# Eight-head graph attention over edges on one Trainium2 core: look-ups of the next chunk put among the sums of this one, one-hot products in batches of two steps on alternating banks, 12 of 64 steps by products

## The chip, the core and the metric

One core of a Trainium2 chip runs the whole kernel: TensorE (PE in the rows; its weight loads are PEld), VectorE (DVE), ScalarE (ACT), GpSimd (POOL) and SyncE (SP), which issues loads. The metric is the device time of one execution in microseconds (us). Lower is better. Lines such as L2122 are lines of the kernel before.

## What is computed

The reference runs four graph layers over 3125 nodes with 128 features and 53125 edges sorted by destination. The change touches one part, the first half of the last layer: attention with eight heads of eight channels.

```python
h = (x @ W).reshape(n, heads, out_ch)              # heads = 8, out_ch = 8
a_src = jnp.einsum('nhc,hc->nh', h, att_src)
a_dst = jnp.einsum('nhc,hc->nh', h, att_dst)
logits = jax.nn.leaky_relu(a_src[src] + a_dst[dst], NEG_SLOPE)
m = jax.ops.segment_max(logits, dst, num_segments=n)
e = jnp.exp(logits - m[dst])
denom = jax.ops.segment_sum(e, dst, num_segments=n)
alpha = e / denom[dst]
msgs = h[src] * alpha[:, :, None]
out = jax.ops.segment_sum(msgs, dst, num_segments=n)
```

## The kernel before

The layers before (two convolutions, a two-head layer, a gated network of five rounds) and the dense second half of the last layer are not touched. `edge_attend` (L1592) calls `edge_chunks` (L1614), which does the edges.

**Steps and chunks.** The sorted edges are cut into 440 steps of 128 edges, one edge per partition, such that all edges of a step end in one tile of 128 nodes. The steps go in seven chunks (`CHUNKS`: six of 64, one of 56). For each step the kernel needs the rows of the 128 source nodes: 64 features and 8 logit terms (`ROWS` = 72).

**Rows of the sources, two ways.** Most steps of a chunk are fetched by GpSimd with one indirect gather each (L1726) from a table in memory. `rows` has two halves that chunks take in turn, so GpSimd waits with the gather of chunk c until the sums of chunk c - 2 are over (semaphore `summed`, signalled by TensorE). The last `DRAWN[c]` steps of a chunk (4 in the first, 8 in the others) are made by products: VectorE compares the source numbers with a tile's node numbers (`find`, L1755, 512 columns: four steps at once, 25 tiles), TensorE multiplies the one-hot columns with the table, kept in three bfloat16 parts, over 25 tiles (`pull`, L2032, four products per tile into banks 6 and 7, after opening products with zeros, L2027), VectorE adds the three parts (`draw`, L1766). These products are placed between the steps of the sums of the chunk before; the ring `one` holds 12 comparisons.

**Look-ups.** The term of the destination node is also found with one-hot columns: VectorE compares places with the partition number (`compare`, L1737), TensorE multiplies with a window of the node table whose offset it loads into registers (`look_up`, L2016; four products for a group of four steps, into banks 5 to 7 in turn), VectorE adds the parts (`add`, L1744). `due` says how many groups must be ready for a chunk: 60 for the first, ten more for each that follows, 110 in all. They stand ahead of the chunk that needs them, after the sums of the chunk before.

**The softmax chain of a chunk.** Logits (L1849), transposes on TensorE (`line_up`, L2042), running maxima along rows on VectorE (L1863), three small products that carry maxima from step to step (`ends_of`, L2053; `carries_of`, L2059; `hold`, L2084), running maxima again (L1892), transposes back (`peaks_of`, L2066), logits less their maxima (L1905 to L1912), exponentials on ScalarE, weights times features on VectorE in two halves (L1919).

**Sums.** TensorE adds each step into the node tile that it belongs to (`sums`, L2094): a product of a one-hot matrix, float32, with the step's 81 columns (L2122) at an address loaded into registers, one load for four steps. In the second half of a chunk, steps without one-hot products get a filler (`keep_busy`, L1504). ScalarE makes the one-hot matrices of the next chunk (L1971) as the sums set them free, and copies the sums of the chunk out at its end (`take`, L1942).

The order on each engine is the order of the calls in its block. On TensorE the loop over chunks is

```python
look_ups(c); line_up(c); node_of(c); ends_of(c); carries_of(c); hold(c); peaks_of(c); sums(c)
```

Of the kernel before, what the change touches and what calls it, by code (L numbers as in the profile page):

```python
# [29 lines left out]
P = 128  # L30
# [21 lines left out]
DRAWN = (4, 8, 8, 8, 8, 8, 8)  # L52
NSRC = NP // 2 - 32
RING = 12
PRING = 6
HRING_T = 3
# [448 lines left out]
class Kernel:  # L505
# [1108 lines left out]
    def edge_chunks(self, ps, table, acc, ad, high, tab, spare_g, spare_t):  # L1614
# [18 lines left out]
        src_wide = self.sb("edge_src_wide", [P, 2, EG * P], F16, st)  # L1633
        one = self.sb("edge_one", [P, RING, EG * P], F16, st)
# [23 lines left out]
        src_in = [nc.alloc_semaphore(f"edge_src_in{b}") for b in range(2)]  # L1658
# [10 lines left out]
        product = lambda g: ps[:, 5 + g % 3, 0:EG * 3 * HEADS]  # L1669
# [24 lines left out]
        with nc.Block() as block:  # L1694
            @block.sync
            def _(e):
                def sources(c):

                    for m in of_chunk[c]:
                        if m >= 2:  # L1700
                            e.wait_ge(ones, (m - 1) * NT)
                        at = (first_step[c] + batches[m][1]) * P
                        e.dma_start(src_wide[:, m % 2, :], self.src_scratch[at:at + EG * P].partition_broadcast(P)).then_inc(src_in[m % 2], 16)
# [10 lines left out]
                sources(0)  # L1714
                for c in range(end + 1):
                    places(due[c - 1] if c else 0, due[c])
                    sources(c + 1)
# [13 lines left out]
            def _(e):  # L1731
# [14 lines left out]
                def find(share):  # L1746

                    for m, lo, hi in share:
                        if lo == 0:
                            e.wait_ge(src_in[m % 2], 16 * (m // 2) + 16)  # L1750
                        for t in range(lo, hi):
                            n = m * NT + t
                            if n >= RING:
                                e.wait_ge(pulled, n - RING + 1)
                            e.tensor_scalar(one[:, n % RING, :], src_wide[:, m % 2, :], self.tile_ids[:, t:t + 1], None,  # L1755
                                            ALU.is_equal).then_inc(ones, 1)
# [73 lines left out]
                for m in of_chunk[0]:  # L1830
                    find([(m, 0, NT)])
                    draw(m)
# [1645 lines left out]
```

## Time and profile before

| what | value |
|---|---|
| median of 3 runs | 3666.12 us (3659.57 to 3672.3) |
| the profiled execution | 3664.48 us, its span 3662.7 us |
| busy PE, PEld, DVE, ACT, POOL | 77%, 59%, 49%, 38%, 25% of the span |
| mean granted TensorE clock | 0.868 |
| stage on edges, first comparison to last copy of sums | 2411.0 to 3346.5 us |
| gathers L1726 | 388, 947 ns in the median, POOL waits 352.0 us for the sums ahead of five of them |
| products L2032, sums L2122 | 1300 and 880 matmuls |

In the rows a matmul's time is its passage through the array; several overlap, so the pace is read from start to start. A wait stands in square brackets behind a row, as the idle time of the engine ahead of it and what ended it; `issue` is time for which the profile shows no releaser. PEclk is the granted share of the full clock of 2.4 GHz.

### The profile page before, as it was taken

To read this page: it belongs to the slowest core of one execution; us is meant where nothing else is said; L and a number is where in the kernel's file an instruction comes from. 1 tells how busy PE (TensorE), PEld (TensorE's weight loads), DVE (VectorE), ACT (ScalarE), POOL (GpSimd) and SP (SyncE) were. 2 spreads that over 40 slices of the span, in tenths; PEclk is the share of its full clock that TensorE was granted. 3 is DMA by queue.
4 is the path that set the end of the run, shared out by engine and by line. 5 is a ranking of instruction groups with operands and counts; after the bars stand their busy time and mean duration, and the time that the engine had idled before them with its cause. 6 is when DMAs were issued, how large, how long until landed. Compare 5 with 4: busy or idle time off the path is not lost. (4 is left out here: it accounts for less than half of the span.)

```text
span 3662.7 us, 44598 instructions
## 1 busy us (share of the span) xinstructions
PE 2817.9 (77%) x15308; PEld 2171.1 (59%) x15308; DVE 1789.1 (49%) x4329; ACT 1377.5 (38%) x2653; POOL 903.5 (25%) x734
## 2 busy tenths in 40 slices
PE   3878888999979999999999999930534414435998
PEld 1446765777757788788788788420334314435675
DVE  6998659999766312212212211420524323334995
ACT  2673246999952211111111111310433213312797
POOL 6010250000025222222222222056052354330000
PEclk8999998999989999999999999955566656666899
DMA  3435440001033222122122220111311011101200
GB/s 112 153 112 177 160 189 37 37 37 41 1 148 148 99 81 86 63 81 86 63 81 86 86 81 32 48 39 25 90 37 30 15 40 35 22 13 68 121 32 18
DMA packets 90231, 266.52 MB, mean 73 GB/s; under 512 B 22048, under 2 KB 70007, under 8 KB 80311
## 3 DMA queue, kind: packets, MB, share of 16 engines
q1 hardware_dynamic: 74783, 238.32, 17.8%
q0 software_dynamic: 15232, 25.35, 3.2%
q8 instruction: 132, 2.16, 0.2%
q14 instruction: 84, 0.69, 0.1%
HBM read 232.33 MB, written 31.29 MB: 72 GB/s over the span
## 5 line engine op out<-in xcount | busy, mean ns | idle before, releaser
L3201 PE MATMUL psum<-gate_stream,parts 128*128 128x384 f32 (+1 forms) x3600 | 669.0, 344 | 8.7 <-ACT x L3241 4.4
L3201 PEld LDWEIGHTS psum<-gate_stream,parts 128*128 128x128 f32 x3600 | 631.3, 189 | 25.8 <-issue 6.1
L3306 POOL CAST gate_stream<-gate_adj 128x1920 fp32r<-128x1920 f16 (+1 forms) x200 | 372.2, 1869 | 838.6 <-PE psum L3201 828.0
L2555 PE MATMUL psum<-gat_h,gat_pair 128*128 128x129 f32 (+1 forms) x3750 | 543.6, 290 | 17.5 <-DVE gat_pair L2359 15.8
L2555 PEld LDWEIGHTS psum<-gat_h,gat_pair 128*128 128x128 f32 (+1 forms) x3750 | 459.0, 191 | 128.9 <-DVE gat_pair L2359 66.2
L1726 POOL DMA_INDIRECT edge_rows<-edge_table,src_idx x388 | 371.3, 957 | 528.0 <-PE psum L2122 352.0
L3340 DVE SCALAR_TENSOR_TENSOR gate_work<-psum,bhh,gate_work 128x384 f32<-128x384 f32 (+1 forms) x80 | 50.1, 627 | 778.2 <-PE psum L3148 762.3
L2359 DVE SCALAR_TENSOR_TENSOR gat_pair<-gat_above,gat_adj 128x512 f32<-128x512 f32 (+3 forms) x525 | 329.2, 627 | 74.8 <-PE psum L2555 36.4
L2459 ACT ACTIVATE psum<-gat_ad_rows,gat_as 128x512 f32<-128x512 f32 (+3 forms) x525 | 336.0, 640 | 16.8
L2468 ACT ACTIVATE gat_above<-psum,gat_as 128x512 f32<-128x512 f32 (+3 forms) x525 | 325.5, 620 | 41.3 <-PE psum L2543 39.0
L2314 DVE SCALAR_TENSOR_TENSOR gat_acc<-gat_adj,gat_q,gat_acc 128x512 f32<-128x512 f16 (+3 forms) x497 | 331.9, 685 | 0.0
L3241 ACT COPY x<-psum 128x384 f32<-128x384 f32 (+1 forms) x72 | 31.9, 490 | 527.3 <-PE psum L3201 527.3
L2032 PE MATMUL psum<-edge_parts,edge_one 128*128 128x216 bf16 x1300 | 185.6, 266 | 57.9 <-issue 57.9
L1013 PE MATMUL psum<-count_hot,count_low 128*128 128x400 f16 x611 | 171.8, 383 | 68.3 <-DVE count_hot L934 36.2
L2122 PE MATMUL psum<-edge_rows,edge_hot 128*128 128x81 f32 x880 | 165.6, 292 | 63.3 <-issue 58.5
L2122 PEld LDWEIGHTS psum<-edge_rows,edge_hot 128*128 128x128 f32 x880 | 144.8, 217 | 67.4 <-issue 66.0
L1013 PEld LDWEIGHTS psum<-count_hot,count_low 128*128 128x128 f16 x611 | 87.5, 144 | 155.2 <-issue 132.9
L934 DVE TENSOR_SCALAR count_hot<-iota_hot,keyt 128x400 f16<-128x400 f16 x611 | 170.3, 345 | 14.8 <-issue 10.6
L1971 ACT ACTIVATE edge_hot<-iota,edge_minus 128x128 f32<-128x128 f32 x440 | 132.2, 391 | 113.7 <-PE psum L2122 113.7
L2032 PEld LDWEIGHTS psum<-edge_parts,edge_one 128*128 128x128 f16 x1300 | 132.6, 111 | 70.5 <-issue 65.8
L3269 ACT ACTIVATE gate_work<-psum,brz 128x384 f32<-128x384 f32 (+1 forms) x80 | 47.1, 589 | 331.6 <-PE psum L3161 331.6
L2543 PE MATMUL psum<-gat_r_rows,gat_pick 6*128 6x512 bf16 (+7 forms) x525 | 152.2, 359 | 8.0 <-ACT psum L2459 6.5
(517 smaller groups left out, 3822.7 us busy)
## 6 DMA issues: line engine op xcount, KB each, us to landing
gate_adj<-adj SPq DMA_DIRECT2D x35, 2400.0 KB, 8.2
gat_adj<-adj SPq DMA_DIRECT2D x8, 3200.0 KB, 10.4
gcn_adj<-adj SPq DMA_DIRECT2D x10, 2400.0 KB, 8.6
adj<-count_stage SPq DMA_DIRECT2D x196, 100.0 KB
edge_place_wide<-row_scratch SPq DMA_DIRECT2D x110, 128.0 KB
gate_adj<-adj SPq DMA_DIRECT2D x5, 2800.0 KB, 9.2
gcn_adj<-adj SPq DMA_DIRECT2D x2, 3200.0 KB, 10.2
edge_rows<-edge_table,src_idx POOLq DMA_INDIRECT x388
```

The source lines that it names most:

```text
L934: e.tensor_scalar(hot[:, j % HRING, :], iota_hot[:], keyt[:, j:j + 1], None, ALU.is_equal).then_inc(hots, 1)
L1013: e.matmul(flat[:, bass.ds(at[j % RL], ROW)], low[:, j // LS % LRING, :, j % LS], hot[:, j % HRING, :], start=False, stop=False, skip_grou ...
L1726: e.indirect_dma_start(out=row(c)[:, s, 0:ROWS], out_offset=None, in_=table, in_offset=bass.IndirectOffsetOnAxis(ap=self.src_idx[:, k:k + ...
L2032: mm = e.matmul(ps[:, 6 + s // 2, (s % 2) * 3 * ROWS:(s % 2 + 1) * 3 * ROWS], one[:, (m * NT + t) % RING, s * P:(s + 1) * P], parts[:, t]. ...
L2122: mm = e.matmul(flat[:, bass.ds(to[k % 4], SUMS)], hot[:, s, :], row(c)[:, s, :], start=False, stop=False, skip_group_check=True)
L2314: e.scalar_tensor_tensor(on, of, q[:, hi, h:h + 1], on, ALU.min, ALU.max).then_inc(most, 1)
L2359: e.scalar_tensor_tensor(on(pair, g % 2), on(above, g % 3), 1e30, cols[:, u % ring, 0:width(u) // W, hi * W:(hi + 1) * W], ALU.min, ALU.mu ...
L2459: e.activation(ps[:, 4 + g % 3, 0:up - lo], ad_rows[:, h, lo:up], ACT.Relu, bias=as8[:, hi, h:h + 1], scale=1.0 - NEG).then_inc(relus, 1)
L2468: e.activation(above[:, g % 3, 0:width(u)], ps[:, 4 + g % 3, 0:width(u)], ACT.Exp, bias=as2[:, hi, h:h + 1]).then_inc(exps, 1)
L2555: mm = e.matmul(ps[0:p, b, a:a + D + 1], pair[:, g % 2, i * P:i * P + p], h1[:, hi, h, :], start=hi == 0 and i % 3 == 0, stop=hi == NT - 1 ...
L3201: mm = e.matmul(ps[:, f, 0:hi - lo], parts[:, t, m, f, :], stream[:, (NGG * i + t // GG) % GR, 0:windows(i), t % GG * W:(t % GG + 1) * W], ...
L3306: e.tensor_copy(stream[:, n % GR, 0:windows(i), :], cols[:, i % 2, 0:windows(i), g * GW:(g + 1) * GW]).then_inc(widened, 1)
```

## The change

- `DRAWN` goes from (4, 8, 8, 8, 8, 8, 8) to (4, 12, 12, 12, 12, 12, 10): fewer steps are gathered, more made by products.
- A batch of products is two steps (`SG`) instead of four: 256 columns per comparison, two products per tile, one bank (6 or 7 in turn) with one opening product, so that a batch waits for the batch before the last to be drawn. The ring `one` holds 24 comparisons, there are four buffers of source numbers.
- The look-ups of chunk c + 1 move from ahead of that chunk into the second half of the sums of chunk c, one each 2.9 steps, with their products in bank 5 alone; VectorE's comparisons and adds for them are put between the comparisons of the one-hot products (`beside_sums`). The 60 look-ups of the first chunk stay where they were.
- The pace of products per step is set by `pull_step`: 150 tiles over 58 steps instead of one tile a step. Fillers are left in the last chunk alone.
- The offsets of the first four sums are loaded ahead of the wait for the weights, and SyncE's loads are ordered by the new need.

```diff
-DRAWN = (4, 8, 8, 8, 8, 8, 8)
+DRAWN = (4, 12, 12, 12, 12, 12, 10)
-RING = 12
+RING = 24
+SG = 2
+SRING = 4
+BEHIND = 12
...
-        batches = [(c, s) for c in range(end + 1) for s in range(by_pool[c], size[c], EG)]
+        batches = [(c, s) for c in range(end + 1) for s in range(by_pool[c], size[c], SG)]
+        product = lambda g: ps[:, 5 + g % 3 if g < due[0] else 5, 0:EG * 3 * HEADS]
+
+        def pull_step(c, j):
+            total = NT * len(of_chunk[c + 1])
+            return 4 + j * (size[c] - 6) // max(total, size[c] - 6)
+
+        def look_step(c, i):
+            return size[c] // 2 + 2 + i * (size[c] - size[c] // 2 - 3) // (due[c + 1] - due[c])
...
+                def beside_sums(c):
+
+                    ahead, looks = of_chunk[c + 1], due[c + 1] - due[c]
+                    total = NT * len(ahead)
+                    adds = [next(j for j in range(total) if pull_step(c, j) >= look_step(c, i)) + BEHIND for i in range(looks)]
+                    for j in range(total):
+                        find(ahead[j // NT], j % NT)
+                        if j >= NT and j % NT == BEHIND:
+                            draw(ahead[j // NT - 1])
+                        if j == RING:
+                            for i in range(min(HRING_T, looks)):
+                                compare(due[c] + i)
+                        for i in range(adds.count(j)):
+                            g = due[c] + adds.index(j) + i
+                            add(g)
+                            if g + HRING_T < due[c + 1]:
+                                compare(g + HRING_T)
...
+                def pull(m, t):
+
+                    bank = ps[:, 6 + m % 2, 0:SG * 3 * ROWS]
+                    if t == 0:
+                        if m >= 2:
+                            e.wait_ge(drawn, m - 1)
+                        e.matmul(bank, zero[:, 0:P], zero[:, 0:SG * 3 * ROWS], start=True, stop=False, skip_group_check=True)
+                    e.wait_ge(ones, m * NT + t + 1)
+                    for s in range(SG):
+                        mm = e.matmul(bank[:, s * 3 * ROWS:(s + 1) * 3 * ROWS], one[:, (m * NT + t) % RING, s * P:(s + 1) * P],
+                                      parts[:, t].rearrange("p n w -> p (n w)"), start=False, stop=t == NT - 1,
+                                      skip_group_check=True)
+                    mm.then_inc(pulled, 1)
...
+                        for j, at in enumerate(pulls_at):
+                            if at == s:
+                                pull(ahead[j // NT], j % NT)
+                        if s == half and looks:
+                            of = offsets(due[c], 1, 0)
+                        if s in looks_at:
+                            i = looks_at.index(s)
+                            if i + 1 < looks:
+                                then = offsets(due[c] + i + 1, 1, (i + 1) % 2)
+                            look_up(due[c] + i, of)
+                            of = then
+                        if c == end and half <= s < size[c] - 1:
+                            self.keep_busy(e, ps[:, 6, :], 1)
...
                 for c in range(end + 1):
-                    look_ups(c)
+                    if c == 0:
+                        look_ups()
                     line_up(c)
```

TensorE before, the end of the first chunk's sums and what follows (edge_rows are sums, busy a filler, edge_tab look-ups):

```order
L2122 MATMUL psum<-edge_rows,edge_hot 128x81
L1504 MATMUL psum<-busy 128x256
L2122 ISA
L2122 MATMUL psum<-edge_rows,edge_hot 128x81
L2007 TENSOR_LOAD edge_tab_r
L2008 ISA
L2007 TENSOR_LOAD edge_tab_r
L2008 ISA
L2016 ISA
L2016 MATMUL psum<-edge_tab,edge_hot_t 128x24
```

The forty look-up products of the second chunk stand here, between the sums and the transposes L2042 of the logits. TensorE with the change, the same place (L2148 are sums, L2061 one-hot products, L2048 look-ups, L2070 the transposes):

```order
L2061 MATMUL psum<-edge_parts,edge_one 128x216 x6
L2048 ISA
L2048 MATMUL psum<-edge_tab,edge_hot_t 128x24
...
L2148 ISA
L2148 MATMUL psum<-edge_rows,edge_hot 128x81
L2061 MATMUL psum<-edge_parts,edge_one 128x216 x4
L2148 ISA
L2148 MATMUL psum<-edge_rows,edge_hot 128x81
L2148 ISA
L2148 MATMUL psum<-edge_rows,edge_hot 128x81
L2070 MATMUL psum<-ident,g_855 128x128 x4
```

The last look-up now stands ahead of the last three sums, and the transposes follow the sums at once. VectorE before, from the weights of the first chunk (L1919) on (edge_one are comparisons for the one-hot products, edge_hot_t for the look-ups, edge_on_dst their adds):

```order
L1919 TENSOR_TENSOR edge_rows<-edge_rows,psum 128x32x64 x2
L1755 TENSOR_SCALAR edge_one<-edge_src_wide,tile_ids 128x512 x37
L1766 TENSOR_REDUCE edge_rows<-psum 128x2x72 x2
L1755 TENSOR_SCALAR edge_one<-edge_src_wide,tile_ids 128x512 x13
L1766 TENSOR_REDUCE edge_rows<-psum 128x2x72 x2
L1737 TENSOR_SCALAR edge_hot_t<-edge_place_wide,pidx 128x512 x3
L1744 TENSOR_REDUCE edge_on_dst<-psum 128x32
```

And with the change:

```order
L1956 TENSOR_TENSOR edge_rows<-edge_rows,psum 128x32x64 x2
L1769 TENSOR_SCALAR edge_one<-edge_src_wide,tile_ids 128x256 x25
L1753 TENSOR_SCALAR edge_hot_t<-edge_place_wide,pidx 128x512 x3
L1769 TENSOR_SCALAR edge_one<-edge_src_wide,tile_ids 128x256 x13
L1779 TENSOR_REDUCE edge_rows<-psum 128x2x72
L1769 TENSOR_SCALAR edge_one<-edge_src_wide,tile_ids 128x256 x25
L1779 TENSOR_REDUCE edge_rows<-psum 128x2x72
L1769 TENSOR_SCALAR edge_one<-edge_src_wide,tile_ids 128x256 x25
L1779 TENSOR_REDUCE edge_rows<-psum 128x2x72
L1769 TENSOR_SCALAR edge_one<-edge_src_wide,tile_ids 128x256 x3
L1760 TENSOR_REDUCE edge_on_dst<-psum 128x32
L1753 TENSOR_SCALAR edge_hot_t<-edge_place_wide,pidx 128x512
```

The first comparisons for the look-ups and their adds stand among the comparisons for the products, and a batch is drawn 13 comparisons into the next.

## Rows read from the trace of the kernel before

**Rows 1.** Timeline of ScalarE, copies of sums: start us, us, line, tile [wait].
```profile
2685.35 1.78 ACT L1942 COPY ht<-psum 128x1944 f32<-128x1944 f32 x1 [0.62 <-PE psum L2122]
...
3182.47 1.78 ACT L1942 COPY ht<-psum 128x1944 f32<-128x1944 f32 x1 [0.62 <-PE psum L2122]
...
3302.24 1.78 ACT L1942 COPY ht<-psum 128x1944 f32<-128x1944 f32 x1 [0.62 <-PE psum L2122]
...
3344.74 1.78 ACT L1942 COPY ht<-psum 128x1944 f32<-128x1944 f32 x1 [26.75 <-PE psum L2122]
```
**Rows 2.** Timeline of GpSimd, first and last gather of turn 1.
```profile
2685.59 0.95 POOL L1726 DMA_INDIRECT edge_rows<-edge_table,src_idx  x1 [135.50 <-PE psum L2122]
...
2754.45 0.95 POOL L1726 DMA_INDIRECT edge_rows<-edge_table,src_idx  x1 [0.30 <-issue]
```
**Rows 3.** Timeline of VectorE in turn 1, three of its waits.
```profile
2734.75 0.26 DVE L1744 TENSOR_REDUCE edge_on_dst<-psum 128x32 f32<-128x96 f32 x1 [10.24 <-remote]
...
2745.95 0.42 DVE L1863 TENSOR_TENSOR_SCAN ht<-edge_cut,psum 128x128 f32<-128x128 bf16 x1 [8.87 <-DMA gcn_adj<-adj]
...
2755.12 0.33 DVE L1881 TENSOR_TENSOR_SCAN edge_carry<-rows_start,edge_carry,psum 8x64 f32<-8x64 f32 x1 [6.13 <-remote]
```
**Rows 4.** Timeline of VectorE and TensorE, last chunk: first logits, first sums.
```profile
3301.53 0.62 DVE L1849 TENSOR_TENSOR g<-edge_rows,edge_floor 128x448 f32<-128x448 f32 x1
...
3320.98 1.35 PE L2122 MATMUL psum<-edge_rows,edge_hot 128*128 128x81 f32 x5 [6.82 <-issue]
```
**Rows 5.** Timeline at the stage's start: a product, the last gather, the first reduction.
```profile
2466.35 0.34 PE L2032 MATMUL psum<-edge_parts,edge_one 128*128 128x216 bf16 x1 [2.46 <-issue]
...
2549.15 0.94 POOL L1726 DMA_INDIRECT edge_rows<-edge_table,src_idx  x1 [0.30 <-issue]
...
2567.17 1.12 DVE L1766 TENSOR_REDUCE edge_rows<-psum 128x144 f32<-128x432 f32 x2 [124.24 <-remote]
```
**Rows 6.** Timeline of TensorE in the sums of the second chunk, at full pace.
```profile
2780.98 0.36 PE L2122 MATMUL psum<-edge_rows,edge_hot 128*128 128x81 f32 x2
2781.18 0.53 PE L2032 MATMUL psum<-edge_parts,edge_one 128*128 128x216 bf16 x4
2781.55 0.36 PE L2122 MATMUL psum<-edge_rows,edge_hot 128*128 128x81 f32 x2
```
**Rows 7.** Timeline of TensorE early in turn 1, two look-ups.
```profile
2688.57 1.13 PE L2016 MATMUL psum<-edge_tab,edge_hot_t 128*128 x8 [0.90 <-issue]
```
**Rows 8.** Windows: stretch, us, busy PE, PEld, DVE, ACT, POOL, granted clock, DMA, GB/s.
```profile
2774.00:2786.00 12.00, 11.89 (x89) 10.98 (x90) 8.78 (x25) 0.62 (x3) 0.00 (x0) 0.75 0.00 1
2786.00:2798.00 12.00, 11.39 (x118) 11.07 (x116) 7.30 (x21) 10.38 (x31) 0.00 (x0) 1.00 0.00 1
```
**Rows 9.** Lines L934 and L1755 (duration ns min/median/max), timeline of VectorE.
```profile
L934 DVE TENSOR_SCALAR count_hot<-iota_hot,keyt x611: 301/321/8367, 36.2 to 313.7; 128x400 f16<-128x400 f16 x153
...
L1755 DVE TENSOR_SCALAR edge_one<-edge_src_wide,tile_ids x325: 333/353/549, 2411.0 to 3293.4; 128x512 f16<-128x512 f16 x163
...
2775.43 3.22 DVE L1755 TENSOR_SCALAR edge_one<-edge_src_wide,tile_ids 128x512 f16<-128x512 f16 x12
```
**Rows 10.** Timeline of VectorE and GpSimd at the stage's start.
```profile
2407.13 2.03 DVE L1819 TENSOR_TENSOR ht<-ht,edge_parts 128x1800 f32<-128x1800 f32 x1 [0.89 <-ACT edge_parts L1954]
2407.72 2.26 POOL L1726 DMA_INDIRECT edge_rows<-edge_table,src_idx  x1 [0.30 <-issue]
2411.00 5.60 DVE L1755 TENSOR_SCALAR edge_one<-edge_src_wide,tile_ids 128x512 f16<-128x512 f16 x18
2411.54 0.95 POOL L1726 DMA_INDIRECT edge_rows<-edge_table,src_idx  x1 [0.30 <-issue]
```
**Rows 11.** Timeline: transposes back in turn 1; last gather and subtraction after them in turn 2.
```profile
2765.85 1.11 PE L2066 MATMUL psum<-ident,ht 128*128 128x128 f32 x4 [9.01 <-DVE ht L1901]
...
2881.14 0.95 POOL L1726 DMA_INDIRECT edge_rows<-edge_table,src_idx  x1 [0.30 <-issue]
...
2888.83 0.69 DVE L1905 TENSOR_TENSOR g<-psum,edge_on_dst 128x512 f32<-128x512 f32 x1 [8.84 <-DMA gcn_vec<-L_gnn_b]
```

More of the change, by code:

```diff
@@ L1712, in places @@
                             place_in[g % PRING], 16)
[L1714 to L1717, printed above, removed]
+                sources(of_chunk[0])
+                places(0, due[0])
+                for c in range(end):
+                    soon = min(due[c + 1], due[c] + PRING)
+                    sources(of_chunk[c + 1][0:SRING])
+                    places(due[c], soon)
+                    sources(of_chunk[c + 1][SRING:])
+                    places(soon, due[c + 1])
             @block.gpsimd
@@ L1830, in _ @@
                 for m in of_chunk[0]:
-                    find([(m, 0, NT)])
+                    for t in range(NT):
+                        find(m, t)
                     draw(m)
@@ L1922, in _ @@
                             fix_held(c)
-                    ahead = of_chunk[c + 1]
-                    if ahead:
-                        find([(ahead[0], 0, NT)])
-                    for m, then in zip(ahead, ahead[1:]):
-                        find([(then, 0, RING)])
-                        draw(m)
-                        find([(then, RING, NT)])
-                    if ahead:
-                        draw(ahead[-1])
+                    if c < end:
+                        beside_sums(c)
                 join_most()
@@ L2094, in sums @@
                 def sums(c):
-                    drawing = len(of_chunk[c + 1])
-                    slots = NT * drawing + 3 * (drawing - 1)
-                    pulls_at = {}
-                    for i, m in enumerate(of_chunk[c + 1]):
-                        for t in range(NT):
-                            s = 4 + (t + (NT + 3) * i) * (size[c] - 6) // max(slots, size[c] - 6)
-                            pulls_at.setdefault(s, []).append((m, t, t + 1))
-                    assert all(s < size[c] - 1 for s in pulls_at)
-                    e.wait_ge(marks, 3 * c + 2)
-                    e.wait_ge(filled, c + 1)
+                    ahead, looks = of_chunk[c + 1], due[min(c + 1, end)] - due[c]
+                    pulls_at = [pull_step(c, j) for j in range(NT * len(ahead))]
+                    looks_at = [look_step(c, i) for i in range(looks)]
+                    assert all(s < size[c] - 1 for s in pulls_at + looks_at)
+                    e.load(out_regs, out_r[0:1, first_step[c]:first_step[c] + 4])
+                    to = [e.snap(r, min_val=0, max_val=4 * 512) for r in out_regs]
                     if c:
@@ L2125, in sums, with look_ups @@
                             mm.then_inc(summed, 1)
-                        pulls = pulls_at.get(s, [])
-                        pull(pulls)
-                        if not pulls and half <= s < size[c] - 1:
-                            self.keep_busy(e, ps[:, 5, :], 1)
-                def look_ups(c):
-                    lo = due[c - 1] if c else 0
-                    pairs = [(g, min(2, due[c] - g)) for g in range(lo, due[c], 2)]
-                    ahead = offsets(*pairs[0], 0) if pairs else None
+                        for j, at in enumerate(pulls_at):
[11 more added lines that the diff above has]
+                            self.keep_busy(e, ps[:, 6, :], 1)
+                def look_ups():
+                    pairs = [(g, min(2, due[0] - g)) for g in range(0, due[0], 2)]
+                    ahead = offsets(*pairs[0], 0)
                     for m, (g, n) in enumerate(pairs):
@@ L2147, in _ @@
                 for m in of_chunk[0]:
-                    pull([(m, 0, NT)])
+                    for t in range(NT):
+                        pull(m, t)
                 e.wait_ge(drawn, len(of_chunk[0]))
```

91 lines of the change are left out of this document (41 added, 50 removed).

## The prediction

> **What bounds the kernel now.** I read the page first, then the timeline of one chunk engine by engine, then the same places in the other chunks. Of the 3664.48 us of the profiled execution (span 3662.7, the rest lies around it) the change touches only the stage of the eight-head layer on edges. ScalarE copies the sums out once per chunk, at the end of that chunk's sums, so its seven copies [rows 1] mark the stage: from the first to the last 659.4 us. I call the time between two of them a turn: the first four last (3182.47 - 2685.35)/4 = 124.3 us on average, the fifth 119.8, the sixth 42.5.
>
> What fills a turn? GpSimd's first gather of turn 1 has waited 135.50 us for the sums [rows 2], because the gather for the chunk after next writes over the rows that these sums read. So every gather begins where a turn begins. In turn 1 it issues 56, one each 1.25 us, from 2685.59 to 2755.4 [rows 2]. During that time TensorE runs the look-ups and then the short transposes and products of the softmax chain, and VectorE waits for each: 10.24 us for a look-up, 8.87 for four transposes, 6.13 for one small product [rows 3]. The last chunk has no gather beside it; there the chain takes 19.5 us from the first logits to the first sum (3301.53 to 3320.98) [rows 4].
>
> The reason is seen where TensorE has nothing but the one-hot products to do, at the start of the stage, beside 116 gathers: a product of 0.34 us comes 2.46 us after the one before, 2.80 from start to start, and since a weight load stands between two, that is **1.40 us for each instruction** [rows 5]. It fits turn 1: a look-up has 8 (four loads, four products) and takes 10.5 us, four transposes have 8 and take 9, the small product has 4 and takes 6. Without gathers a step of the sums with four products takes 0.57 us for 12 instructions [rows 6]. So while gathers are issued TensorE is held to 1.40 us per instruction whatever it does, and a turn is: gather, return to speed, then the sums (37 us).
>
> **The change.** It moves the look-ups out of the gather's time into the sums before, where they are cheap, and has the products make 12 of 64 steps instead of 8, so that 52 gathers remain (46 instead of 48 in the last gather). But the sums of the next chunk then begin inside the gather.
>
> *Sums.* At full clock a step is 0.20 us of sum (2780.98 to 2781.18) and each product 0.0925 (0.37 for four) [rows 6]. A chunk gets 12 x 25 = 300 products instead of 200: +9.3 us. Opening blanks: six instead of four, +0.4 (taken as two products each). Ten look-ups: two of them with their register loads take 1.13 + 0.90 = 2.03 us before the hold sets in [rows 7], 1.02 each. Without the loads, four products cost at most the 0.37 of [rows 6], and these have 24 columns instead of 216, so 0.25. Between the two I take 0.25, as the sums issue a load of their own every four steps beside the same pace, so +2.5. Fillers that go, -0.5, and the offsets loaded ahead of the wait, -0.6. The first chunk's sums, which have no gather beside them: **+11.0**. Work at full clock in a later chunk: 64 x 0.20 + 300 x 0.0925 + 1.1 (blanks) + 0.2 (held product) + 2.5 = 44.3 us. The clock adds 3: over the first 12 us of the sums the granted clock is 0.75, half the time at each of 0.50 (1.2 GHz) and 1.00 (2.4 GHz), and 1.00 behind that [rows 8].
>
> *VectorE.* 150 comparisons of 256 columns replace 50 of 512. One of 512 takes at least 333 ns, one of 400 301 ns [rows 9]; on that line 256 take 260, of which some 70 overlap the next (12 in 3.22 us [rows 9] start 0.26 apart). 150 x 0.19, ten comparisons of places, ten adds and six reductions of 0.5 make 37 to 39 us beside 47 of TensorE: hidden. Its cover is the products; if a comparison cost 0.26, VectorE would need 48 us and the two would be level.
>
> *Turns 1 to 4.* Gather: 51 x 1.25 + 0.95 = 64.7 us, and 0.9 taken for wide float32 operations of VectorE beside it [rows 10]: 65.6. The chain starts at once; its 30 TensorE instructions fall largely where the hold still sets in (two look-ups at full speed [rows 7]), so the sums start some 20 to 27 us into the turn. From there to the gather's end TensorE does 27 instructions at 1.40 us, or up to 57 if the hold sets in later because less was asked; I take 40, five steps. Return to speed: in turn 1, 10.4 us after the last gather, four transposes take 1.11 us again; in turn 2 the four that were issued inside the gather are done 6.7 us after it [rows 11]. But TensorE will now push without a pause, as at the start of the stage, where the last product came 17 us after the last gather (the reduction that waits for it starts at 2567.17, the last gather ended at 2550.1 [rows 5]). Ends 8 and 18; I take 12, nearer to turns with as many gathers, with some 16 instructions done. So 56 instructions, 2.7 us of work, lie in 77.6 us, and 44.3 - 2.7 + 3 = 44.6 follow: **122.2 us** instead of 124.3.
>
> *Turn 5*, gather of 46 and 250 products, no look-ups: 58.1 + 12 + 37.3 = **107.4** instead of 119.8. *Turn 6*: 42.0. *Start of the stage*: four gathers fewer, between 0 and -5, taken -3; the products are as many as before.
>
> Sum: 4 x 122.2 + 107.4 + 42.0 = 638.2, against 659.4: -21.2; with +11.0 and -3.0, **-13.2 us**. 3664.5 - 13.2 = 3651.3; the median of the runs shown is 1.6 above the profiled execution, so **3653**.
>
> **A rule against it.** At the start of the stage a gather takes 2.26 us instead of 0.95 beside a 2.03 us VectorE operation on two float32 inputs; among 18 comparisons in the 5.60 us behind it one takes 0.95 again [rows 10]. The Trainium skill, SBUF — State Buffer, section "SBUF: two separate sides", says that VectorE in a two-port fast mode locks GpSimd out of the shared port and starves its descriptor writing. By that rule taken for all 16-bit comparisons the gather of each turn would grow. The rows show it for the wide float32 operations alone.
>
> **Rivals.**
> *Slow return* (slower): TensorE, fed without a pause, comes back only 18 us after the gather, as at the start of the stage. 65.6 + 18 + 45.0 = 128.6 four times, 113.8, 42.0: +10.8, with +11.0 and -3.0 it is +18.8, **3685**. For it: [rows 5], the only place with a constant load. Against: twice as many gathers came before them. It decides from about 15 us on, where five turns have given back the gain. 0.20.
> *Register loads on the path* (slower): 0.8 us more for each of the 50 look-ups moved, +40 at most, **3693**. 0.07.
> *Quick return*: 8 us, and 57 instructions ahead of it: 117.4 four times, 102.6, **3629**. For it: turns 1 and 2 [rows 11]. 0.15.
> *Gather starved by comparisons*: some 30 of a turn's 150 fall beside the gather, 6 us each turn, +30, **3683**. Against: [rows 10]. 0.05.
> *TensorE not held at all*: chain 20 and sums 48.5 make turns of 68.5: **3391**. Against, plainly: [rows 3, 5]. The Trainium skill, SBUF — State Buffer, section "SBUF: two separate sides", says that TensorE's port never waits on anyone and that DMA and compute cannot slow each other; the 1.40 us of this trace do not agree. 0.02.
> That the change would not do what it says is excluded by the order of the instructions: the look-ups do stand between the sums.
>
> **Numbers.** A measurement of this kernel can tell some 0.3% (11 us) from no change. The forecast has 0.51, spread over 3630 to 3676: 0.28 faster, 0.21 the same, 0.02 slower. With the rivals: faster 0.45, the same 0.28, slower 0.27. Range 3622 to 3692: it leaves out the outer parts of quick return, slow return and register loads, and the unheld case.
>
> **What the profile would show.** Right: VectorE's waits of 10 us for look-ups gone; first logits within 1 us of a turn's start; first sum 20 to 30 us into the turn; then steps of many us until the gather ends, full pace 10 to 14 us later at 0.7 us a step; copies 122 us apart; first sums 47 us. Wrong: copies 128 apart or more (return, or pace above 0.75), gather spacing above 1.3 us, VectorE late with its comparisons so that TensorE waits for them at full clock, or sums running at pace inside the gather.

## The result and the profile after

The changed kernel takes 3579.28 us in the median of 8 runs (3573.56 to 3581.51), the kernel before 3664.72 beside it: a ratio of 0.9763, 95% interval 0.9752 to 0.9774. That is faster by 85 us where the prediction had 13, and below the lower end of its range (3622). The profiled span is 3575.9 us against 3662.7, so the two traces differ by 86.8 us, about as much as the medians (85.4).

In the timeline of ScalarE after the change the copies of the sums mark the turns, as in [rows 1]:

```profile
2687.41 1.78 ACT L1972 COPY ht<-psum 128x1944 f32<-128x1944 f32 x1 [4.47 <-PE psum L2148]
2797.46 1.78 ACT L1972 COPY ht<-psum 128x1944 f32<-128x1944 f32 x1 [4.46 <-PE psum L2148]
...
3122.08 1.78 ACT L1972 COPY ht<-psum 128x1944 f32<-128x1944 f32 x1 [4.47 <-PE psum L2148]
3214.60 1.78 ACT L1972 COPY ht<-psum 128x1944 f32<-128x1944 f32 x1 [2.52 <-PE psum L2148]
3257.69 1.78 ACT L1972 COPY ht<-psum 128x1944 f32<-128x1944 f32 x1 [26.32 <-PE psum L2148]
```

Turns 1 to 4 last (3122.08 - 2687.41)/4 = 108.7 us instead of 124.3, turn 5 92.5 instead of 119.8, turn 6 43.1 instead of 42.5. The six fell by 89.1 us in all; the first copy stands 2.1 later, since the first sums grew to 45.7 us (from 35.9) while the stage's start became shorter.

Where in a turn did the time go? VectorE's first logits and TensorE's first sums of turn 1:

```profile
2687.73 0.69 DVE L1886 TENSOR_TENSOR g<-edge_rows,edge_floor 128x512 f32<-128x512 f32 x1
...
2706.62 1.99 PE L2148 MATMUL psum<-edge_rows,edge_hot 128*128 128x81 f32 x8 [6.19 <-DVE edge_rows L1956]
```

The first sum stands 19.2 us behind the copy: beside the gather the chain from logits to first sum now takes 18.9 us, as without one (19.5 [rows 4]). The windows of turn 2 (stretch, us, busy PE, PEld, DVE, ACT, POOL with the number of instructions, granted clock, DMA, GB/s) show what TensorE does from there:

```profile
2797.50:2816.70 19.20, 3.74 (x16) 2.00 (x16) 15.95 (x40) 9.84 (x23) 14.74 (x15) 0.64 0.15 27
2816.70:2833.50 16.80, 16.80 (x136) 15.73 (x137) 15.04 (x64) 3.93 (x14) 14.36 (x8) 0.81 0.18 40
2833.50:2870.50 37.00, 8.18 (x31) 4.14 (x29) 1.98 (x6) 2.85 (x4) 28.16 (x30) 0.55 0.17 30
2870.50:2877.50 7.00, 2.40 (x11) 1.86 (x12) 1.18 (x5) 0.00 (x0) 0.00 (x0) 0.50 0.03 5
2877.50:2881.50 4.00, 4.00 (x26) 3.62 (x24) 4.00 (x22) 0.00 (x0) 0.00 (x0) 0.53 0.02 4
2881.50:2906.00 24.50, 24.50 (x278) 24.09 (x275) 18.71 (x85) 13.58 (x34) 0.00 (x0) 1.00 0.20 55
```

Read the counts: 16.8 us of free pace in which 273 instructions (matmuls and loads) start, although gathers run; then 37 us of hold with 60, 0.62 us each on average (they come in small groups at first, and one by one, mostly 0.70 or 1.40 us apart, from some 13 us into it); the gather ends, and it takes 7 us with 23 more before the engine is steadily busy, at the lower level (0.50 is 1.2 GHz), and 4 more until the upper one (1.00) is granted. Only 24.5 us are left to do then.

The gather itself became longer, by one instruction. GpSimd in turn 1 (52 gathers):

```profile
2708.91 8.28 POOL L1742 DMA_INDIRECT edge_rows<-edge_table,src_idx  x1 [0.30 <-issue]
...
2760.03 0.94 POOL L1742 DMA_INDIRECT edge_rows<-edge_table,src_idx  x1 [0.30 <-issue]
```

and VectorE at that place:

```profile
2708.89 4.97 DVE L1769 TENSOR_SCALAR edge_one<-edge_src_wide,tile_ids 128x256 f16<-128x256 f16 x25
2713.78 0.86 DVE L1753 TENSOR_SCALAR edge_hot_t<-edge_place_wide,pidx 128x512 bf16<-128x512 bf16 x3
2714.57 2.64 DVE L1769 TENSOR_SCALAR edge_one<-edge_src_wide,tile_ids 128x256 f16<-128x256 f16 x13
```

One gather stands from 2708.91 to 2717.19, as long as 41 comparisons follow each other without a gap (2708.89 to 2717.21). Turns 1 to 4 have one of 8.3 to 8.4 us each, and the last gather ends 73 us into the turn. During this standstill TensorE runs free.

### The profile page after: what moved, and what is told of

Read it like the earlier page. It is cut to its first block and busy times, and to the rows that moved or that the text cites. A ratio compares the mean times of both kernels' runs of the same rounds, so it can differ in the third digit from the quotient of the medians.

```text
span 3575.9 us, 46361 instructions
## 1 busy us (share of the span) xinstructions
PE 2882.6 (81%) x15833; PEld 2223.9 (62%) x15833; DVE 1870.2 (52%) x4940; ACT 1373.0 (38%) x2653; POOL 917.5 (26%) x712
## 5 line engine op out<-in xcount | busy, mean ns | idle before, releaser
L2591 PEld LDWEIGHTS psum<-gat_h,gat_pair 128*128 128x128 f32 (+1 forms) x3750 | 459.0, 191 | 129.8 <-DVE gat_pair L2395 67.1
L1742 POOL DMA_INDIRECT edge_rows<-edge_table,src_idx x366 | 385.6, 1054 | 455.8 <-PE psum L2148 286.8
L2061 PE MATMUL psum<-edge_parts,edge_one 128*128 128x216 bf16 x1850 | 273.6, 276 | 167.6 <-issue 144.6
L2061 PEld LDWEIGHTS psum<-edge_parts,edge_one 128*128 128x128 f16 x1850 | 193.4, 112 | 202.1 <-issue 170.3
L2148 PE MATMUL psum<-edge_rows,edge_hot 128*128 128x81 f32 x880 | 182.7, 305 | 88.4 <-issue 59.7
L1769 DVE TENSOR_SCALAR edge_one<-edge_src_wide,tile_ids 128x256 f16<-128x256 f16 x925 | 192.3, 283 | 73.8 <-remote 36.8
L2148 PEld LDWEIGHTS psum<-edge_rows,edge_hot 128*128 128x128 f32 x880 | 155.5, 228 | 92.6 <-issue 90.7
L1779 DVE TENSOR_REDUCE edge_rows<-psum 128x144 f32<-128x432 f32 x37 | 22.4, 607 | 291.9 <-remote 165.9
```

The lines of the kernel that those rows point to most:

```text
L1742: e.indirect_dma_start(out=row(c)[:, s, 0:ROWS], out_offset=None, in_=table, in_offset=bass.IndirectOffsetOnAxis(ap=self.src_idx[:, k:k + ...
L1769: e.tensor_scalar(one[:, n % RING, :], src_wide[:, m % SRING, :], self.tile_ids[:, t:t + 1], None, ALU.is_equal).then_inc(ones, 1)
L2061: mm = e.matmul(bank[:, s * 3 * ROWS:(s + 1) * 3 * ROWS], one[:, (m * NT + t) % RING, s * P:(s + 1) * P], parts[:, t].rearrange("p n w -> ...
L2148: mm = e.matmul(flat[:, bass.ds(to[k % 4], SUMS)], hot[:, s, :], row(c)[:, s, :], start=False, stop=False, skip_group_check=True)
L2591: mm = e.matmul(ps[0:p, b, a:a + D + 1], pair[:, g % 2, i * P:i * P + p], h1[:, hi, h, :], start=hi == 0 and i % 3 == 0, stop=hi == NT - 1 ...
```

## Experiments

What had to be told apart: does the hold come from gathers at all, from the look-ups, from the time since the gather began, or from how much is asked of TensorE; is the standstill a loss; and does the return follow every gather? The turns are times between copies of the sums; "gather" is the end of the last gather behind the copy in turn 2. Where the table says one run, the reading rests on the turns of its trace: turns 2 to 4 differ by at most 1.4 us, in e9 by 3.1.

| kernel | us | ratio to before (95%) | first sums | turns 1 to 4, mean | gather |
|---|---|---|---|---|---|
| the change | 3579.28 | 0.9763 (0.9752 to 0.9774) | 45.7 | 108.7 | 73.0 |
| e1 no gathers from chunk 2 on | 3377.87 | one run | 45.9 | 67.1 | none |
| e2 8 of 64 by products | 3557.86 | 0.9712 (0.9693 to 0.9732) | 36.9 | 105.4 | 78.5 |
| e3 before, look-ups all ahead | 3627.56 | 0.9905 (0.9888 to 0.9922) | 36.5 | 109.3 | 70.8 |
| e4 comparisons after the gather | 3598.43 | one run | 45.5 | 112.9 | 65.5 |
| e5 short runs of comparisons | 3612.02 | one run | 49.9 | 116.1 | 67.1 |
| e6 4 of 64 | 3561.9 | 0.9728 (0.9711 to 0.9744) | 33.7 | 106.8 | 83.1 |
| e7 e3, comparisons halved | 3616.96 | one run | 35.9 | 104.4 | 75.5 |
| e8 2 of 64 | 3567.86 | 0.9743 (0.9715 to 0.9772) | 32.6 | 108.1 | 83.5 |
| e9 three pauses of the gather | 3573.39 | one run | 46.7 | 101.7 | runs over |
| e10 three longer pauses | 3605.96 | one run | 45.8 | 107.7 | runs over |
| e11 e2, one pause | 3545.93 | 0.966 (0.9629 to 0.969) | 38.5 | 103.6 | 85.6 |
| e12 e2, two pauses | 3528.7 | 0.9607 (0.9585 to 0.9628) | 38.2 | 99.7 | 95.1 |
| e13 e4, copies on ScalarE | 3597.22 | one run | 46.3 | 112.3 | 65.4 |

**e1.**
```diff
-                for c in range(end + 1):
+                for c in range(2):
```


> The changed kernel with the gathers of chunks 2 to 6 left out: their sums read rows that earlier gathers left. Theory A: TensorE is held only where gathers are issued and it has work without a pause. Then no turn has a hold: the chain takes 19 us as after the change, the sums 46 to 48 behind it, so turns 1 to 4 take 65 to 69 us instead of 108.6, turn 5 some 57 instead of 92.5, and the time is about 3377. Rival B: the hold comes from the sums themselves (their register loads, the waits for comparisons) and not from the gathers. Then the turns stay at 100 or more and the time above 3540.


3377.87 us, turns 67.1: theory A, its time to the microsecond (turn 5 takes 59.6, where some 57 were expected). The windows of its second turn, behind the chain:
```profile
2774.60:2780.00 5.40, 5.36 (x24) 4.63 (x25) 5.40 (x20) 0.00 (x0) 0.00 (x0) 0.50 0.00 0
2780.00:2823.00 43.00, 43.00 (x454) 42.10 (x452) 34.56 (x161) 20.36 (x51) 0.00 (x0) 0.96 0.17 41
```
No stretch is held. Gathers are needed for the hold, and with it they cost 41.6 us of each turn (108.7 - 67.1).

**e3.** Before, with `due = [groups for c in range(end + 1)]`.


> The kernel before with all 110 look-ups made ahead of the first chunk, so that none stands in a gather's time or among the sums; the rest is as before. The 50 moved ones cost some 50 us ahead of the first chunk. Theory A (TensorE is held only where gathers meet work without a pause): the chain is free, first sum 19 to 21 us into the turn, 15 or more steps of sums before the hold, turns 104 to 112 instead of 124, time 3620 to 3650. Rival B, the look-ups with their register loads bring on the hold: no hold is left, turns 70 to 80, time near 3480. Rival C, the hold sets in some 7 us after the first gather whatever TensorE does: the chain is held as before, turns 118 to 124, time 3690 to 3715.


3627.56 us, turns 109.3: A; B and C fall. The chain is free with 56 gathers beside it, the first sum at 19.2 us. The windows of its second turn:
```profile
2847.20:2866.30 19.10, 3.71 (x15) 1.96 (x15) 15.99 (x39) 9.88 (x23) 14.51 (x15) 0.58 0.16 27
2866.30:2874.60 8.30, 8.26 (x41) 7.15 (x42) 5.02 (x13) 0.00 (x0) 6.17 (x8) 0.53 0.16 27
2874.60:2918.00 43.40, 5.64 (x22) 2.73 (x19) 0.75 (x2) 0.00 (x0) 32.98 (x35) 0.53 0.18 30
```
83 instructions start at free pace, then 41 in 43.4 us, 1.06 each. Only the number of free steps was missed: 9, where 15 were expected. The starts do not tell the whole hold. Once the ring is full, VectorE makes a comparison only when TensorE's semaphore says that a buffer has been used, and in this turn it waits:
```profile
2887.66 0.38 DVE L1755 TENSOR_SCALAR edge_one<-edge_src_wide,tile_ids 128x512 f16<-128x512 f16 x1 [16.34 <-remote]
2904.45 0.36 DVE L1755 TENSOR_SCALAR edge_one<-edge_src_wide,tile_ids 128x512 f16<-128x512 f16 x1 [16.41 <-issue]
```
TensorE's records have the first four products done at 2871.06; their signal comes at 2887.64, 16.6 us later, and the next wait ends 16.8 us after that: 12 instructions of a step at 1.40 us. Behind the gather the signals of six such groups, 24 products, come within 0.38 us (2926.15 to 2926.53), where 24 products alone take 2.2 us at full clock [rows 6]. So what is late beside the gathers is the signal of work that the records have as done, and the starts fall behind some instructions after it. The look-ups at the head of a turn had cost 124.3 - 109.3 = 15.0 us a turn: they brought on the hold some 7 us into it, and the chain then ran held.

**e4.** In `beside_sums`:
```diff
+                    e.wait_ge(fetched[arrival[c + 1]], landed[c + 1])
```


> The changed kernel in which VectorE begins a turn's comparisons, and so TensorE its products, only when the gather of the turn has landed. The sums stop at the fifth step until then, so TensorE rests for 40 us beside the gather. If the standstill of one gather (8.3 us) comes from the comparisons, the gather takes 65 to 66 us here instead of 73. If the slow return belongs to a TensorE that was held, it runs at full pace at once: turns of 112 to 115. Rival: a return of some 9 us follows every gather whatever TensorE did: turns of 120 to 123.


Turns of 112.9, and the longest step from gather to gather in turn 2 is 1.48 us: the standstill does come from the comparisons. Timeline of the last gather and the first comparisons of turn 2, and windows behind them:
```profile
2865.24 0.94 POOL L1742 DMA_INDIRECT edge_rows<-edge_table,src_idx  x1 [0.30 <-issue]
...
2867.74 2.44 DVE L1769 TENSOR_SCALAR edge_one<-edge_src_wide,tile_ids 128x256 f16<-128x256 f16 x12 [45.55 <-DMA edge_rows<-edge_table,src_idx]
```
```profile
2866.00:2872.00 6.00, 3.92 (x22) 3.48 (x23) 4.26 (x22) 0.00 (x0) 0.18 (x1) 0.50 0.04 7
2872.00:2876.00 4.00, 4.00 (x34) 3.75 (x34) 2.79 (x14) 0.00 (x0) 0.00 (x0) 0.74 0.04 13
```
TensorE, which rested, is at work 2 us after the gather; what slows it then is the clock: 45 instructions in 3.92 us at 0.50, 0.087 us each, twice the 0.044 of the changed kernel's last window (553 in 24.5 us at 1.00). The 7 us of the changed kernel belong to an engine that was held, not to the gather.

**e5 and e7: the standstill.** e5 sets `RING = 12`, `BEHIND = 6`; e7 is e3 with
```diff
-                            e.tensor_scalar(one[:, n % RING, :], src_wide[:, m % 2, :], ...
+                            for h in (slice(0, 2 * P), slice(2 * P, 4 * P)):
+                                inst = e.tensor_scalar(one[:, n % RING, h], src_wide[:, m % 2, h], ...
```


> The changed kernel with half the ring for the comparisons (12 instead of 24, adds and reductions 6 comparisons behind instead of 12), so that VectorE makes at most some 12 comparisons in a row. Theory A (the run of 39 to 42 comparisons is what stops one gather for 8.3 us): gathers of 1 us, the last ends at 65 to 67 us of the turn instead of 73. If the standstill only moves work (TensorE is free while it lasts), the hold sets in at 26 to 29 us with fewer steps done and the turns stay at 106 to 111; if it costs its 8 us, turns of 99 to 102. Rival: the standstill has another cause: one gather of 8 us stays and the turns are 108 as before.

> The kernel before with all look-ups ahead (as e3), each comparison of 512 columns made in two halves of 256. In e3 12 comparisons of 512 in a row, 0.26 us apart, stopped no gather. Theory P (short comparisons in close order keep GpSimd out, whoever issues them): one gather of 3 to 5 us in each turn, beside the first 24 halves. Rival T (a run has to last longer than some 5 us, or it is another instruction of the changed kernel): no gather over 1.6 us, gather over by 71 us as in e3. The turns stay at 107 to 112 in both.


Timelines of VectorE and GpSimd, of e3, e7 and e5 in turn:
```profile
2758.34 3.66 DVE L1755 TENSOR_SCALAR edge_one<-edge_src_wide,tile_ids 128x512 f16<-128x512 f16 x12
2758.92 0.94 POOL L1726 DMA_INDIRECT edge_rows<-edge_table,src_idx  x1 [0.30 <-issue]
```
```profile
2764.10 6.31 DVE L1756 TENSOR_SCALAR edge_one<-edge_src_wide,tile_ids 128x256 f16<-128x256 f16 x30
2764.66 5.69 POOL L1726 DMA_INDIRECT edge_rows<-edge_table,src_idx  x1 [0.30 <-issue]
```
```profile
2824.60 2.42 DVE L1769 TENSOR_SCALAR edge_one<-edge_src_wide,tile_ids 128x256 f16<-128x256 f16 x12
2825.17 2.56 POOL L1742 DMA_INDIRECT edge_rows<-edge_table,src_idx  x1 [0.30 <-issue]
```
Twelve of 512 columns leave the gathers alone, 30 of 256 stop one for 5.69 us, 12 of 256 for 2.56. And the standstill is a gain, as e7 shows best. In e5 the gather ends 6 us earlier than in the change, the hold sets in at 28 us of the turn instead of 36, and the turn is 7.4 us *longer*, outside both of its expected ranges (not all of that is the standstill's: half the ring makes VectorE late at the end, where steps 40 to 63 take 19 us instead of 16 to 17, and lengthens the first sums, which have no gather beside them, by 4.2 us). In e7 the gather ends 4.7 us later than in e3 and the turn is 4.9 us *shorter*, below the 107 that both theories allowed. TensorE starts 216 instructions ahead of the hold instead of 83.

**e2, e6, e8: the number of drawn steps.** e2 is the change with `DRAWN = (4, 8, 8, 8, 8, 8, 8)`, e6 has 4 throughout, e8 (4, 2, 2, 2, 2, 2, 2). In e6 and e8 VectorE's adds for look-ups that would stand past the last comparison follow behind it.


> The changed kernel with 8 of 64 steps by products again (56 gathers a turn), look-ups and two-step batches as in the change: it tells the part of the 12 steps from the part of the look-ups. Theory A (a turn is the gather with its standstill, the return, and what is left of the sums): gather 5 us longer, 100 products fewer, of which 60 to 100 lie behind the gather, 5.5 to 9 us; turns 104 to 107 instead of 108.6, time 3560 to 3575, a little faster than the change. Rival: the gain comes from the four gathers fewer, the products are hidden in the gather's time: turns 113 or more, time 3600 or more.

> The changed kernel with 4 of 64 steps by products (60 gathers a turn, 100 products). Theory A, by the step from 12 to 8 (gather 5 us longer, turns 3.2 us shorter, first sums 8.8 us shorter): turns of 100 to 104, first sums of 28 us, start of the stage 1 to 4 us later, time 3525 to 3545, faster than with 8. Rival: with so many gathers the gather is the bound: its end at 81 to 83 us plus the return and the second half of the sums gives turns of 107 or more, time 3560 or more.

> The changed kernel with 2 of 64 steps by products (62 gathers a turn, 50 products). Theory A: gather 2.5 us longer than with 4, 50 products fewer, turns of 98 to 103, first sums of 24 us, time 3515 to 3540. Rival: the gather is the bound: turns of 107 or more, time 3560 or more.


e2 as expected, the time a little below its range. e6 and e8 go the rival's way, their turns grow again (106.8, just below the rival's 107, and 108.1): step 32 starts at 34 and 42 us, but the look-ups and the rest behind it wait out a hold that lasts until step 37, at 85 and 92 us, past the gather's end at 83. So the 12 of 64 cost 3.3 us a turn and 8.8 in the first sums against 8 of 64, and the saved gathers don't pay for it.

**e9 to e12: pauses on purpose.** GpSimd waits ahead of chosen gathers for a count of TensorE's pulls; `PACE` is {21: 57, 26: 97, 31: 137} in e9, {21: 68, 26: 119, 31: 150} in e10, on e2 {22: 56} in e11 and {22: 52, 28: 84} in e12 (the first two also cap the count at the chunk's own):
```diff
+                        if c >= 2 and s in PACE:
+                            e.wait_ge(pulled, NT * of_chunk[c][0] + PACE[s])
```


> The changed kernel with GpSimd's gather of each turn paced: gathers 21, 26 and 31 of the chunk wait until TensorE has done 57, 97 and 137 of the chunk's 150 pulls (two products each), about 5 us of pause after every 6 us of gathers. Theory A (the hold sets in some 6 to 10 us after gathers meet TensorE work without a pause, and a pause of the gathers before that starts the count anew): TensorE stays free, the sums are done 67 to 72 us into the turn, the gather ends at 80 to 86 us and sets the turn: 83 to 90 us instead of 108.6, time 3470 to 3500. Rival: the standstill helps in no such way, a pause only makes the gather longer: the hold sets in at 36 us as in the change, the waits come late in it, turns of 115 or more, time above 3605.

> As e9 with longer pauses, some 8 us: gathers 21, 26 and 31 wait for 68, 119 and 150 pulls. Theory A: no hold either, sums done 67 to 70 us into the turn, the gather ends at 89 to 93 us, turns of 91 to 96. If 5 us are too short a pause to start the count anew and 8 are enough, this one is free and e9 is held. Rival as in e9: turns of 115 or more.

> The kernel of e2 (8 of 64 steps by products) with one pause of the gather: its gather 22 waits for 56 of the turn's 100 pulls, some 6 us from where the hold sets in in e2 (36 us into the turn). Theory A (a pause before the hold starts the count anew, so 6 us of pause buy 6 us free in it and some 6 behind it, while a turn that is shorter than the gather is not possible): gather ends at 84 to 86 us, turns of 97 to 103 instead of 105.4, time 3520 to 3545. It is kept to one pause, as in e9 and e10 the gather ran over into the next chain, which then took 30 us instead of 19. Rival: pauses buy nothing: turns of 108 or more, time 3570 or more.

> As e11 with two pauses: gather 22 waits for 52 pulls, gather 28 for 84. Theory A: gather ends at 85 to 91 us, the sums at 75 to 95, turns of 93 to 103 if the gather ends before the sums, up to 108 if it runs over and the next chain is held. Rival as in e11: turns of 110 or more.


e9 and e10 missed their times: turn 1 is over after 81.0 and 80.4 us, but its gather runs over into the next chain, and turns 2 to 4 take 107 to 110 and 116 to 118 us. In e9's turn 2 that chain needs 30 us from logits to first sum instead of 19, and VectorE and TensorE show why:
```profile
2799.97 0.46 DVE L1934 TENSOR_TENSOR_SCAN ht<-edge_cut,edge_carried,psum 128x128 f32<-128x128 bf16 x1
2804.61 0.69 DVE L1941 TENSOR_TENSOR ht<-ht 128x512 f32<-128x512 f32 x1 [4.18 <-DMA folded<-folded_rows]
2806.73 1.11 PE L2097 MATMUL psum<-ident,ht 128*128 128x128 f32 x4 [9.71 <-DVE ht L1941]
```
L1941 waits for nothing but the signal of the scans ahead of it on VectorE itself (the DMA that the row names was long over), and starts 4.18 us after their end. So the hold is not TensorE's alone, and here too a signal is late. e11 and e12, with fewer pauses, did shorten the turn: e11 to 103.6 us (just above the 97 to 103 expected, as its time is above its range), e12 to 99.7 (93 to 103), though its gather ends at 95 us, not at 85 to 91. Two gathers of e12's turn 2 behind their pauses, and windows of that turn:
```profile
2831.47 0.95 POOL L1745 DMA_INDIRECT edge_rows<-edge_table,src_idx  x1 [5.50 <-PE psum L2064]
...
2850.13 1.02 POOL L1745 DMA_INDIRECT edge_rows<-edge_table,src_idx  x1 [11.37 <-PE psum L2064]
```
```profile
2809.60:2834.00 24.40, 24.05 (x211) 22.61 (x212) 18.65 (x79) 11.06 (x32) 16.18 (x10) 0.87 0.13 33
2834.00:2862.00 28.00, 20.08 (x165) 17.62 (x163) 10.26 (x46) 9.29 (x20) 12.93 (x14) 0.79 0.26 60
2862.00:2885.00 23.00, 0.00 (x0) 0.00 (x0) 0.26 (x1) 0.00 (x0) 17.42 (x19) 0.50 0.16 29
```
By TensorE's records the long hold is gone: the sums end some 72 us into the turn, and the engine is idle behind them. Those who wait for it see otherwise; the last sums and ScalarE's copy:
```profile
2860.63 1.01 PE L2151 MATMUL psum<-edge_rows,edge_hot 128*128 128x81 f32 x4
...
2889.74 1.78 ACT L1975 COPY ht<-psum 128x1944 f32<-128x1944 f32 x1 [36.47 <-remote]
```
The signal of the sums comes at 2889.71, 28.1 us after their record ends and 4.8 after the last gather (2884.91); VectorE waits 23.74 us for a look-up in the meantime. So the hold has moved behind TensorE's work, where it delays signals alone, and the turn ends when the gather, lengthened by 8.4 + 5.5 + 11.4 us, lets them through. Of the versions that run all gathers it is the fastest, ahead of both kernels.

**e13: whose hold is it?** e4 with
```diff
+                        for j in range(200):
+                            inst = e.copy(flood[0:1, j:j + 1], self.ident[0:1, 0:1])
```
on ScalarE, a spare tile that nobody reads.


> The kernel of e4 (TensorE has nothing to do beside the gather from 23 us of the turn on) with 200 copies of one element on ScalarE in each turn, put behind its exponentials some 17 us into the turn; they go to a spare tile and no one waits for them but the one-hot matrices behind them on ScalarE. In the last turn the same 200 stand without a gather beside them. Theory E (what is held beside gathers is instructions of any engine, when many come without a pause): the copies start at one spacing in the last turn and at the start of the others, and after 80 to 300 of them beside the gather they come 0.5 us and more apart, until it ends. Theory T (only TensorE is held): the copies have the same spacing in all turns and run through; turns as in e4, 112 to 114 us, if they end before the gather does.


Theory E. The timeline of ScalarE in turn 2, and windows of these copies alone (stretch, us, busy ACT with their number, clock, DMA, GB/s):
```profile
2817.93 1.76 ACT L2021 CAST edge_flood<-ident 1x1 bf16<-1x1 f32 x18
...
2829.74 0.19 ACT L2021 CAST edge_flood<-ident 1x1 bf16<-1x1 f32 x1 [1.21 <-issue]
...
2873.84 13.44 ACT L2021 CAST edge_flood<-ident 1x1 bf16<-1x1 f32 x143 [0.51 <-issue]
```
```profile
2825.00:2868.00 43.00, 6.18 (x32) 0.50 0.18 29
2874.50:2887.00 12.50, 12.50 (x136) 1.00 0.11 35
3251.60:3270.20 18.60, 18.59 (x200) 0.50 0.00 1
```
Without a gather (last row) 200 copies run through, 0.093 us apart. Beside the gather 18 do, earlier than the 80 expected, and then they come mostly **1.40 us apart** (some 0.70), the very step of TensorE in [rows 5], until 8 us after the last gather. TensorE rests beside the gather here, as in e4, and is not slowed by ScalarE's hold: its steps stand within 1 us of e4's. So each engine is held by what it has issued itself. The time is 3597.22 us (one run), as e4's.

## Why the prediction was wrong

It got right what the pieces cost without a hold: first sums +9.8 us (predicted 11.0); comparisons of 256 columns 0.195 us apart (0.19); first logits 0.3 us into the turn; chain and sums of 67 us with no gather beside them (68.5 in the last rival; e1 made its condition true, at 3377.87 against 3391). The order of events was right too: free, held, return, rest.

The step that failed is the sentence "TensorE does 27 instructions at 1.40 us, or up to 57 if the hold sets in later because less was asked; I take 40". It spread the held rate over the whole stretch from the first sum to the gather's end, while the rows already said that a hold sets in by what was asked before: early in turn 1 it came after two look-ups at full speed [rows 7]. The chain asks for little, so the sums began unheld at 19.2 us, not at 20 to 27; 83 instructions started before the hold where no gather stood still (e3), 273 where one did; then 60 under it. So 333 instead of 40 had started at the gather's end. That is the size of the miss: after the return 24.5 us remained instead of 44.6.

The reading of [rows 5] had a flaw of its own. TensorE's next row behind those products, in the kernel before, is
```profile
2570.04 0.60 PE L2001 MATMUL psum<-cut,edge_spread_rows 64*128 64x512 bf16 x1 [80.95 <-issue]
```
The last product is thus done by the records at 2489.1, 61 us before the last gather ended; the reduction at 2567.17 got its signal 78 us late. What came 17 us after the gather was this signal, not a product, so the upper end of the return, 18 us, was no measure of how soon TensorE works again.

The other terms, by turn: *Gather* 65.6 predicted, 73.0 measured. This is the rival "gather starved by comparisons", held at 0.05: its mechanism is there (6 us predicted, 7.4 measured), its sign for the turn is not, since e7, and less cleanly e5, show that the standstill is worth more than it costs. The rule that stood against the change, of the Trainium skill, SBUF — State Buffer, section "SBUF: two separate sides", says that VectorE in a two-port fast mode locks GpSimd out of a shared port. The trace agrees in that GpSimd is kept out beside VectorE's comparisons (8.28, 5.69 and 2.56 us); it does not for the 12 comparisons of 512 columns, 0.26 us apart, beside which a gather takes 0.94. Reading [rows 10] as an acquittal of all 16-bit comparisons was wrong: they showed the wide ones alone. *Return* 12 predicted; 7 us of hold and 4 at the lower clock are 11, but with 73 instructions done in it, not 16. *Turn 5* 92.5 instead of 107.4 for the same reasons. *Stage start* -7.2 (first look-up 2563.35 against 2570.58) instead of -3.

Of the rivals, "slow return" and "register loads on the path" are out: the return took 11 us and not 18, and in e1 the sums with ten look-ups take 67.1 - 19.2 = 47.9 us, about the 44.3 + 3 predicted. "Quick return" had the right direction, and its 117.4 us a turn the same mistake. For "TensorE not held at all" the prediction cited the same section of the Trainium skill, that TensorE's port waits for no one and that DMA and compute cannot slow each other. Compute does go slower beside the gathers here, 108.7 us a turn against 67.1 (e1), against the second half of that. Whether a port waits, no run shows; that e13's copies of one element are held at the same step as TensorE's instructions speaks against it.

Where the 15.6 us a turn came from can now be split, along this one order of steps: look-ups away from the head of the turn -15.0 (e3), comparisons short enough to stop a gather -4.9 (e7, one run), look-ups put among the sums and the rest of e2's arrangement +1.0 (e2 against e7, less than e2's own turns differ, 103.9 to 107.2), 12 instead of 8 steps by products +3.3 (the change against e2). The fewer gathers that 12 steps by products leave do not pay.

What stays open: what it is that fills while gathers are issued, and why it empties when they pause. The traces give the step (0.70 and 1.40 us, on TensorE and ScalarE alike), and that signals are late before starts are, and no cause; nor did a run part the issue of the gathers from their transfers. The Trainium skill, NOTIFIC — the notification-queue block, section "7.1 Overflow: three behaviours, one of which stalls the engine", says that this block's inner pipeline always holds its producers back rather than lose a record; no run here shows whether that is at work.

## What to carry to other kernels

Beside a stream of GpSimd gathers an engine here could issue only so many instructions in close order before it crawled until the gathers paused; so put light, latency-bound work beside the head of the gather, and dense short instructions elsewhere. When a hold depends on what was asked before, count the instructions up to its onset in the trace instead of spreading its rate over the whole stretch. Compare the record of an instruction with the start of whoever waits for it: under a hold the one may lie tens of us before the other, and an engine that looks idle may not have reported yet. A standstill on an engine off the path may be what keeps the path free: before removing it, try it both ways, and pace the gather on purpose if it helps.

## What the runs showed of the hardware

- Beside gathers an engine that issues many instructions is held to one per 1.40 us or, less often, per 0.70: TensorE [rows 5] and ScalarE's copies of one element (e13), the latter after 18 at full pace.
- The signals of finished work are late under it: 16.6 us for the first products of a turn (e3), 28.1 for the last sums (e12), 78 at the stage's start (before). VectorE waited 4.18 us for a signal of its own (e9).
- A pause of the gathers sets it free: after a standstill of 8.4 us the next hold of TensorE's starts came some 6 us after gathers resumed (the change); with pauses of 5.5 and 11.4 us added all sums had started 71 us into the turn, though their last signal came at 99.9 (e12).
- Comparisons of 256 columns, 0.195 us apart, stop a gather for as long as they follow each other (38 of them and 3 of 512 columns for the look-ups: 8.28 us); 12 of 512 columns, 0.26 apart, do not; one in each 1.25 us, the step of the gathers, starts 0.48 behind the one before (e3).
